# The order of two edge-list counts, and where a sort and a masked maximum are done

### Which function is being tuned?

```python
a1 = n_feature @ attn_l
a2 = n_feature @ attn_r
a = leaky_relu(a1[src] + a2[dst], 0.2)
amax = segment_max(a, dst, num_segments=N)
ex = exp(a - amax[dst])
att = ex / segment_sum(ex, dst, num_segments=N)[dst]
...
e_max = segment_max(e, dst, num_segments=M)
denom = segment_sum(exp(e - e_max[dst]), dst, num_segments=M)
```

### What does the change do?

The first list is counted first, as soon as its own order check is known, and the second list's check has its own round through TensorE later. The 13 rounds of the sort, its decoding and its checks are split in ten parts and laid between the groups of the first list's one-hots. The projection of the gather's tables moves behind the first count. Inside the second count VectorE now also splits the tables, copies the row of a1 from PSUM (spread by TensorE in two pieces after groups 2 and 3), makes the mask from C1 and takes the maxima. Both counts are now copied out by ScalarE and VectorE together; before, ScalarE alone copied C2. The lines of ScalarE come first, then TensorE's, then VectorE's.

```diff
...
-            def evacuate_counts(C):
-                s.copy(C[:, :, 0:500], PS[0:P, 0:5, 0:500])
-                s.copy(C[:, 0:4, 500:625], PS[0:P, 5, 0:500].rearrange("p (m c) -> p m c", m=4))
-                s.copy(C[:, 4, 500:625], PS[0:P, 6, 0:125]).then_inc(S["counts_out"], 1)
...
-            act.wait_ge(S["fold_var"], 1)
-            s.activation(foldS, foldS, ACT.Sqrt).then_inc(S["fold_std"], 1)
-            act.wait_ge(S["onehot_used"], TOP)
-            evacuate_counts(C2)
...
-                    act.wait_ge(S["onehot_used"], TOP + 4 * i)
+                    act.wait_ge(S["onehot_used"], 4 * i)
...
+            act.wait_ge(S["consts"], 14)
+            act.wait_ge(S["usual_ready"], 1)
...
-            act.wait_ge(S["onehot_used"], TOP + NT1)
+            act.wait_ge(S["onehot_used"], NT1)
...
+            act.wait_ge(S["fold_var"], 1)
+            s.activation(foldS, foldS, ACT.Sqrt).then_inc(S["fold_std"], 1)
+            act.wait_ge(S["onehot_used"], NT1 + TOP)
+            s.copy(C2[:, 0:3, 0:500], PS[0:P, 0:3, 0:500])
+            s.copy(C2[:, 0:4, 500:625], PS[0:P, 5, 0:500].rearrange("p (m c) -> p m c", m=4)).then_inc(S["counts_out"], 1)
...
-            pe.wait_ge(S["table_in"], 16)
-            project("table", [PS[0:P, 4, 16 * j:16 * j + 14] for j in range(J)], S["table_ready"])
...
-            pe.wait_ge(S["consts"], NCONST)
-            pe.wait_ge(S["usual_ready"], 1)
-            mm(PS[0:1, 7, 0:2], ones_col[:], usual[:], start=True, stop=True).then_inc(S["usual_psum"], 1)
-            pe.wait_ge(S["usual_known"], 1)
+            pe.wait_ge(S["consts"], 14)
+
+            def usual_sum(k):
+
+                pe.wait_ge(S["usual_ready"], k)
+                mm(PS[0:1, 7, 0:2], ones_col[:], usual[:], start=True, stop=True).then_inc(S["usual_psum"], 1)
+                pe.wait_ge(S["usual_known"], k)
+            clear(range(7))
+            usual_sum(1)
             flag = pe.value_load(is_usual[:, 0:1], min_val=0, max_val=1)
-            none_left = pe.value_load(is_usual[:, 1:2], min_val=0, max_val=1)
-            clear(range(7))
...
-            with pe.If(none_left < 1):
-                with pe.Fori(0, NREST // 4) as i:
-                    for u in range(4):
-                        count2(4 * i + u, u, (0, N), "rest_onehot", "rest_used")
-            for r, near in enumerate(NEAR2):
-                with pe.Fori(2 * r, 2 * r + 2) as i:
-                    for u in range(4):
-                        count2(4 * i + u, u, near)
-            pe.wait_ge(S["counts_out"], 1)
-            clear(range(7))
             with pe.If(flag > 0):
...
-            pe.wait_ge(S["counts_out"], 3)
-            spread(0, lambda j: TAB[:, j, 4:5].to_broadcast([P, P]), P, S["a1_row"])
+            usual_sum(2)
+            none_left = pe.value_load(is_usual[:, 1:2], min_val=0, max_val=1)
+            pe.wait_ge(S["table_in"], 16)
+            project("table", [PS[0:P, 7, 16 * j:16 * j + 14] for j in range(J)], S["table_ready"])
+            pe.wait_ge(S["counts_out"], 2)
+            clear(range(7))
+            with pe.If(none_left < 1):
+                with pe.Fori(0, NREST // 4) as i:
+                    for u in range(4):
+                        count2(4 * i + u, u, (0, N), "rest_onehot", "rest_used")
+
+            def a1_row(js):
+
+                for j in js:
+                    ins = mm(PS[0:P, 7, (j % 4) * P:(j % 4) * P + P], TAB[:, j, 4:5].to_broadcast([P, P]), idn,
+                             start=True, stop=True)
+                ins.then_inc(S["a1_row"], 1)
+            for r, near in enumerate(NEAR2):
+                with pe.Fori(2 * r, 2 * r + 2) as i:
+                    for u in range(4):
+                        count2(4 * i + u, u, near)
+                if r == 2:
+                    pe.wait_ge(S["tables_split"], 1)
+                    a1_row(range(4))
+                if r == 3:
+                    pe.wait_ge(S["a1_sb"], 1)
+                    a1_row(range(4, 5))
+            pe.wait_ge(S["counts_out"], 4)
...
-            pe.wait_ge(S["tables_split"], 1)
+            pe.wait_ge(S["tables_split"], 2)
...
-            link(v.tensor_reduce(usual[0:P, 0:1], inside, AX, ALU.min))
-
-
+            v.tensor_reduce(usual[0:P, 0:1], inside, AX, ALU.min).then_inc(S["usual_ready"], 1)
...
-            for r in range(ROUNDS):
-                link(v.max(out=top[:, 8 * r:8 * r + 8], in_=key))
-                link(v.match_replace(out=key, in_to_replace=top[:, 8 * r:8 * r + 8], in_values=key, imm_value=-1.0))
...
-            dve.wait_ge(S["table_ready"], 1)
-            link(v.tensor_copy(TAB[:], PS[0:P, 4, 0:80].rearrange("p (j c) -> p j c", c=16)[:, :, 0:14]))
-            dve.wait_ge(S["consts"], 9)
-            src16 = tab16[:, 0, :, 0:27].rearrange("p j (a b) -> p j a b", b=3)
-            dst16 = tab16[:, 1, :, 27:42].rearrange("p j (a b) -> p j a b", b=3)
-            split([src16[:, :, :, c] for c in range(3)], TAB[:, :, 0:9], tabr[:])
-            split([dst16[:, :, :, c] for c in range(3)], TAB[:, :, 9:14], tabr[:, :, 0:5])
...
+            def is_known(k):
+
+                dve.wait_ge(S["usual_psum"], k)
+                v.tensor_scalar(is_usual[:], PS[0:1, 7, 0:2], 128 - 0.5, None, ALU.is_gt).then_inc(S["usual_known"], 1)
+                dve.wait_ge(S["usual_known"], k)
+            is_known(1)
+            dve.wait_ge(S["consts"], 14)
+            in_order = dve.value_load(is_usual[:, 0:1], min_val=0, max_val=1)
+            SORT = [(0, 2), (2, 4), (4, 6), (6, 8), (8, 9), (9, 10), (10, 11), (11, 12), (12, 13)]
+
+            def sort_part(n):
+
+
+                count = [2 * SORT[n][0] if n < len(SORT) else 2 * ROUNDS]
+
+                def made(ins):
+                    count[0] += 1
+                    ins.then_inc(S["sort_step"], 1)
+                    dve.wait_ge(S["sort_step"], count[0])
+                if n < len(SORT):
+                    for r in range(*SORT[n]):
+                        made(v.max(out=top[:, 8 * r:8 * r + 8], in_=key))
+                        made(v.match_replace(out=key, in_to_replace=top[:, 8 * r:8 * r + 8], in_values=key, imm_value=-1.0))
+                    return
+                decode(id2, top, made)
...
+                made(v.tensor_tensor(usual[:, 1:2], usual[:, 1:2], s_in[:, 0:1], ALU.max))
+                v.tensor_scalar(usual[:, 1:2], usual[:, 1:2], 0.0, None, ALU.is_lt).then_inc(S["usual_ready"], 1)
+
+            with dve.If(in_order > 0):
+                for m in range(J):
+                    t0 = m * TILES_PER_NODE_TILE
+                    if m > 0:
+                        sort_part(2 * m - 1)
+                    for u in range(4):
+                        onehots(id1, t0 + u, u, P, (0, 1) if u < 3 else (1,), t0 + u - 3 if t0 + u > 3 else None, usual_node_tiles(t0 + u))
+                    with dve.Fori(t0 // 4 + 1, t0 // 4 + TILES_PER_NODE_TILE // 4 - 1) as i:
+                        for u in range(4):
+                            onehots(id1, 4 * i + u, u, P, (0, 1) if u < 3 else (1,), 4 * i + u - 3, [m])
+                    sort_part(2 * m if m < J - 1 else 8)
+                    if m == J - 1:
+                        sort_part(9)
+                    for u in range(4):
+                        t = t0 + TILES_PER_NODE_TILE - 4 + u
+                        onehots(id1, t, u, P, (0, 1) if u < 3 else (1,), t - 3, usual_node_tiles(t))
+            with dve.Else():
...
+            dve.wait_ge(S["consts"], NCONST)
+            is_known(2)
+            none_left = dve.value_load(is_usual[:, 1:2], min_val=0, max_val=1)
+            dve.wait_ge(S["onehot_used"], NT1)
+            v.tensor_copy(C1[:, 3:5, 0:500], PS[0:P, 3:5, 0:500])
+            v.tensor_copy(C1[:, 4, 500:625], PS[0:P, 6, 0:125]).then_inc(S["counts_out"], 1)
...
+            ids2_onehots(0, 1)
+            dve.wait_ge(S["table_ready"], 1)
+            link(v.tensor_copy(TAB[:], PS[0:P, 7, 0:80].rearrange("p (j c) -> p j c", c=16)[:, :, 0:14]))
+            src16 = tab16[:, 0, :, 0:27].rearrange("p j (a b) -> p j a b", b=3)
+            dst16 = tab16[:, 1, :, 27:42].rearrange("p j (a b) -> p j a b", b=3)
+            split([src16[:, :, :, c] for c in range(3)], TAB[:, :, 0:9], tabr[:])
+            split([dst16[:, :, :, c] for c in range(3)], TAB[:, :, 9:14], tabr[:, :, 0:5])
+            v.tensor_copy(s5b[:], TAB[:, :, 13]).then_inc(S["tables_split"], 1)
+            ids2_onehots(1, 2)
             dve.wait_ge(S["l0_in"], 48)
             v.tensor_scalar_add(foldS, row("v"), EPS).then_inc(S["fold_var"], 1)
             dve.wait_ge(S["fold_std"], 1)
             link(v.reciprocal(foldS, foldS))
-            ids2_onehots(2, 4)
+            ids2_onehots(2, 3)
+            dve.wait_ge(S["a1_row"], 1)
+            v.tensor_copy(a1s[:, 0:500], PS[0:P, 7, 0:500]).then_inc(S["a1_sb"], 1)
+            ids2_onehots(3, 4)
+            dve.wait_ge(S["a1_row"], 2)
+            link(v.tensor_copy(a1s[:, 500:625], PS[0:P, 7, 0:125]))
+
```

(92 more changed lines are left out.)

### What does the profiler show before the change?

The page is one execution under the profiler, slowest core; times in us unless marked ns, Lnnn a source line. Parts: engine busy times, 40 slices in busy tenths (PEclk is TensorE's granted clock), DMA queues, the critical chain, the costliest instruction groups (busy, mean ns, idle before and its releaser), DMA issues.

```text
span 1197.9 us, 16435 instructions
## 1 busy us (share of the span) xinstructions
PE 989.8 (83%) x5215; PEld 693.1 (58%) x5215; DVE 651.0 (54%) x1780; ACT 390.3 (33%) x595; POOL 23.2 (2%) x40
## 2 busy tenths in 40 slices
PE   2599898898887999799886687987686399999586
PEld 2588554454335767677655536765355277777365
DVE  6778798898647777640213863134862631111460
ACT  0000588676543344211200332116742221111011
POOL 5000000000000000000000000000000000000100
PEclk9999899899898999799897799987887699999778
DMA  8000000000000000011000000210000002222001
GB/s 259 19 1 1 1 1 1 1 1 2 1 1 1 1 1 1 2 53 61 27 1 1 0 1 27 62 53 1 1 1 0 1 27 62 61 61 66 4 18 39
DMA packets 13760, 27.53 MB, mean 23 GB/s; under 512 B 1540, under 2 KB 3808, under 8 KB 13320
## 3 DMA queue, kind: packets, MB, share of 16 engines
q1 hardware_dynamic: 13704, 26.78, 7.4%
HBM read 26.13 MB, written 0.64 MB: 22 GB/s over the span
## 4 chain that ended last, share of the span: by engine, by line
PE 70%; DVE 18%; ACT 5%; issue 4%; DMA 1%; DVEq 0%; SPq 0%; ACTq 0%
PE PS L1075 13%; PE PS L1049 13%; PE PS L966 6%; PE PS L793 5%; PE PS L855 4%; PE PS L1136 2%; PE PS L747 2%; PE PS L770 2%; PE PS L741 2%; PE PS L1251 2%; PE PS L955 2%; PE PS L904 2%; PE PS L836 1%; PE PS L892 1%; PE PS L1147 1%
## 5 line engine op out<-in xcount | busy, mean ns | idle before, releaser
L1049 PE MATMUL PS<-XT,wtile 128*128 128x500 f32 (+1 forms) x576 | 170.6, 441 | 0.8 <-ACT gateT_ids L718 0.8
L1075 PE MATMUL PS<-wtile,hid_all 128*125 128x256 f32 x720 | 167.7, 381 | 4.3 <-DVE hid_all L1747 3.7
L1049 PEld LDWEIGHTS PS<-XT,wtile 128*128 128x128 f32 x576 | 100.5, 197 | 74.1 <-issue 69.3
L1075 PEld LDWEIGHTS PS<-wtile,hid_all 128*125 128x125 f32 x720 | 129.7, 188 | 23.2 <-DVE big L1733 4.0
L558 ACT ACTIVATE hid_all<-PS,cols 128x625 f32<-128x625 f32 x72 | 56.2, 783 | 254.5 <-PE PS L1049 188.0
L1747 DVE TENSOR_TENSOR hid_all<-hid_all,big 128x625 f32<-128x625 f32 x48 | 38.8, 811 | 155.7 <-ACT hid_all L558 155.6
L966 PE MATMUL PS<-big 125*125 125x257 f32 x384 | 106.2, 387 | 0.0
L793 PE MATMUL PS<-hid_all 128*125 128x176 bf16 (+11 forms) x520 | 79.0, 299 | 8.2 <-DVE hid_all L1484 8.1
L793 PEld LDWEIGHTS PS<-hid_all 128*125 128x125 bf16 x520 | 66.4, 145 | 16.9 <-DVE hid_all L1484 9.5
L1587 DVE TENSOR_SCALAR big<-big,node_id 125x500 bf16<-125x500 f16 x248 | 67.9, 345 | 7.7 <-PE PS L855 6.8
L1447 DVE TENSOR_SCALAR hid_all<-node_iota,id 125x125 bf16<-125x125 f16 (+2 forms) x280 | 65.8, 311 | 8.8 <-PE PS L773 6.9
(11 more groups left out here) (388 smaller groups left out, 1506.5 us busy)
## 6 DMA issues: line engine op xcount, KB each, us to landing
wtile<-in_wffn SPq DMA_DIRECT2D x72, 256.0 KB, 2.5
rows<-in_rows SPq DMA_DIRECT2D x1, 1728.5 KB, 16.1
wmat<-in_wmat SPq DMA_DIRECT2D x1, 1483.0 KB, 14.1
rows<-in_rows SPq DMA_DIRECT2D x1, 1300.0 KB, 16.0
X<-in_x SPq DMA_DIRECT2D x1, 625.0 KB
out_x<-X SPq DMA_DIRECT2D x1, 625.0 KB
wout<-in_wout SPq DMA_DIRECT2D x1, 512.0 KB, 17.1
big<-in_idxrow SPq DMA_DIRECT2D x2, 156.2 KB
```

The costliest lines, as they stand in the source:

```text
L1049: ins = mm(wide(2 * (u % 2))[:, c0:c1, :], wtile[:, u, h * 128:h * 128 + 128], XT[:, h, c0 * P:c1 * P], start=(h == 0), stop=(h == 1 and n ...
L1075: ins = mm(yv(j), src[:, u % 2, j * P:j * P + P], wtile[:, u, 256:512], start=first and j % 2 == 0, stop=False, skip_group_check=True)
```

### How long did it take before?

| | |
|---|---|
| time, median of 3 runs | 1198.88 us (1197.13 to 1199.36) |
| profiled execution | 1199.65 us, span 1197.9 us |
| TensorE busy | 989.8 us, 83% of the span |
| VectorE busy | 651.0 us, 54% |
| ScalarE busy | 390.3 us, 33% |
| mean granted TensorE clock | 0.910 of full speed |

### What happened to the run time?

Run time went up by 1.4%.

The changed kernel takes 1215.41 us (median of 4 runs, 1214.27 to 1217.55) against 1198.75 us: 16.7 us slower, ratio 1.0135 with a 95% interval of 1.0111 to 1.0159. The forecast was 1196.0 us. The profiled execution of the changed kernel took 1214.92 us, with a span of 1213.2 us.

A forecast was written before the change was run, and what follows sets the result against it. Three engines take turns: VectorE paces the first count, TensorE the second's middle. 113.5 + 87 + 6 + 6.5 = 213 against 215.64 at the gather, some 2.6 us saved, nothing after: 1196.0 us, 1190 to 1203 at 8 in 10.

The forecast's parts named there:

- VectorE's free quarter: Second list's count, middle: VectorE is busy 15 of 20 us, so most of the moved work was to fit there.
- the term of 6 us: Second list's count: 6 us added to its old 87 for the drains and the earlier table split.
- The first count starts at 24.5 us: Opening: constants near 19.5 us, clears 3.2, flag 1.5, so counting starts at 24.5 instead of 42.56, 18 us forward.
- The sort is not hidden, as VectorE paces the first count: First list's count: the sort's 16.4 us are VectorE work laid into a count that VectorE already paces.
- The forecast of 81 us for that count: First list's count: 65 us of one-hots plus 16 of sort, about 81 us, ending near 105.5.
- The turn between the counts takes 8 us: Between the two counts: flag, table projection, copies and clears make the former 5.6 us about 8.
- The end, from the last count to the gather, shrinks from 10.6 to 6.5 us: Behind the second count: copies, id rows, cast and one-hots remain, so 10.6 us become about 6.5.
- drains and transition at full price of 9 and 9 us: Second count and transition: at 9 us each, gather at 217.5 or later, kernel about 1202 us; slower by over 0.2% got 0.24.

### Why was the prediction wrong?

The forecast was a small gain, the result a loss of 16.7 us. The main cause is the work that was laid into the second list's count. With the spread of a1, the mask, the maxima and the last table split put back behind that count, the kernel took 1207.1 instead of 1215.4 us, 8.3 of the 16.7, and the count 89.3 instead of 102.0 us. With GpSimd's opening work moved as well, it took 1202.6 us.

- *Most of the moved work fits VectorE's free quarter inside the second list's count, and 6 us cover the drains (TensorE running out of one-hots) and the table split.* This is the step that failed: the term of 6 us measured 14.8, by which that count grew. The work that was then put back had kept VectorE busy for 6.9 us in the count (78.7 against 71.9), but had cost 12.7 us, 8.3 of them in TensorE's waits for one-hots (17.9 against 9.6).

  The two waits for the spread row of a1 were seen, but priced too low. At each, VectorE stood still for 3.6 us until TensorE had emptied all four one-hot buffers and spread its part of a1. Then TensorE stood still while VectorE copied and refilled them, for 1.3 us the first time and 4.3 us the second, when the four fold products came in between. With only these two waits moved one group later, the count took 95.2 us: 6.8 us for two waits, to about 2 us, as the count with all the work in it took 102.0 to 104.5 us in three traces.

  The further 5.9 us down to 89.3 are, by difference, the mask, the maxima, the last table split, the copies and the spread itself. The free quarter was the mean of a window. An engine that serves another through four buffers can use only as much of it at once as those buffers hold, and late in the count it was not there: in the kernel before, VectorE was already busy 24.6 of the last 27.2 us. This reading of the 5.9 us is argued from the windows and not shown by a run of its own. The last 2.1 us over the old 87.2 fit the first table split, about 2.2 us of VectorE work ahead of the second group, but the same count took 91.3 us in the run with GpSimd's work moved too, and no run took that split out alone.
- *The first count starts at 24.5 us.* It started at 29.8. The sum took durations from the old trace, where GpSimd's opening work lay beside the sort's rounds, which kept their 0.43 and 0.41 us there. The reordering put key preparation and one-hots there instead. In the profiled execution a step of the key preparation that took 0.29 us before took 4.66 us, ending only behind a GpSimd memset, and a one-hot took 2.13 us, ending only behind a GpSimd subtraction. Which of them is held differs between executions: in two other traces with the same opening that step kept its 0.29 us and the first matmul came at 25.8 us, but the first count ended at 113.0 us, only 0.7 us earlier. With that GpSimd work moved elsewhere the first matmul came at 24.7 us. Alone this gave 3.1 us, which is within the noise; on top of the maxima put back it gave 4.5 us (1207.1 to 1202.6), which is clear of it.
- *The sort is not hidden, as VectorE paces the first count.* Right. With the sort in one piece ahead of the count, the count took 68.3 us instead of 83.9, a difference of 15.6 us for a sort of 16.4. Starting earlier while doing the sort later was nearly an exchange: against the kernel before, 12.75 us earlier, 14.2 us longer. The forecast of 81 us for that count was 2.9 us low, as it put 65 us for the one-hots, and without the sort the count takes 68.3.
- *The turn between the counts takes 8 us.* Right, 8.3 us, of which the table projection is 4.4.
- *The end, from the last count to the gather, shrinks from 10.6 to 6.5 us.* It shrank to 5.4. This gain is real, and the second count paid it back more than twice over.

The forecast's own way of being wrong, drains and transition at full price of 9 and 9 us, named the place but came to 1202 us; its terms add up to a gather at 217.0 us and not 217.5, which is about 1200. The counts' order itself is not the main loss: with both costs taken out and the first list still first, the kernel took 1202.6 us, ratio 1.0016 to the kernel before (0.9996 to 1.0035).

What stays open: of the 16.7 us, 3.8 are not taken out by any run. About 1.5 us of the span lie behind the gather's start, where the code is unchanged; that stretch took between 982.0 and 985.1 us in the seven traces, so it may be no more than the difference between executions.

### What carries over to other kernels?

Idle time read as a share of a window is not room for work: ask how far the engine can run ahead, here four buffers, and never let the producer wait for the consumer to finish a whole group when a wait one group later serves as well. Here the mask, the maxima and the last table split, moved off a serial stretch, saved 5.6 us there and cost 12.7 inside a pipelined one. And when instructions change places, look at what the other engines do in the new place; a duration from the old trace was measured beside other neighbours.

### What did the runs show of the hardware?

GpSimd held VectorE up in some operations and not in others. Beside the 4.36 us memset of the kernel before, the sort's rounds keep their time:

```profile
19.44 4.36 POOL L378 MEMSET C2T<- 125x5120 bf16 x1
...
19.82 0.41 DVE L1402 MATCH_REPLACE8 big<-big 128x256 f32<-128x256 f32 x1
...
20.27 0.43 DVE L1401 MAX8 big<-big 128x8 f32<-128x256 f32 x1
```

Beside the same memset a tensor-scalar step went from 0.29 to 4.66 us in the profiled execution of the changed kernel. Where that step came a little earlier, as in the run with only the two waits for a1 moved, it kept its 0.29 us, but there the one-hots beside GpSimd's small memsets, casts and subtraction took 7.10 us for 11, against 3.36 us for 14 in the run with GpSimd's opening work moved:

```profile
17.12 0.29 DVE L1408 TENSOR_SCALAR big<-big 128x256 f32<-128x256 f32 x1
...
23.99 7.10 DVE L1428 TENSOR_SCALAR hid_all<-node_iota,id 125x625 bf16<-125x625 f16 x11 [1.06 <-issue]
```

The Trainium skill, page "SBUF — State Buffer", section "Who interferes with whom", says that copies, casts and tensor-scalar operations in VectorE's two-port modes take a port pair that GpSimd needs too, and that whichever engine comes second is held up for a whole instruction rather than slowed. These traces agree that the wait lasts to the end of the other engine's instruction: the 4.66 us step ends 0.14 us behind the memset (18.55 plus 4.36 is 22.91; 18.39 plus 4.66 is 23.05). Which of the two came second they do not show, as the record of the held step begins 0.16 us ahead of the memset's.
